# Squares of the centred rows taken from on-chip memory, a reordered start, and column means on TensorE

### Which function is being tuned?

```
x = data                                   # 16384 x 4096, f32
x = x + LN( LN(x) @ (W * blockmask(mask)).T )    # W 4096 x 4096, mask by 32 x 32 blocks
x = x + LN( lora_ffn( LN(x) ) )                  # base_W 4096 x 4096 and 28 experts of rank 8, top 2
LN(z) = (z - mean(z)) / sqrt(var(z) + 1e-5)      # over the last axis
blockmask = (sum of the 32 x 32 block of mask) > 0
```

### Which lines change?

- The extra pass over x for the variance is gone. ScalarE squares half a centred tile of `xT` (128 x 2048, bf16) and writes the squares with the block index innermost; VectorE sums groups of 16 neighbours into 128 bf16 numbers per partition; eight tiny products of TensorE per four tiles (`sv`) sum over the partitions.
- The mask is applied to the first columns alone, half by half; their column sums are 32 products of TensorE with a matrix of ones (before: 14 additions of VectorE in f32), and the mean's share is corrected on VectorE in the accumulator of each tile (`c_cr`) in place of in the weights.
- The order of the first two jobs is changed: tile t+1 of job 0 now stands beside tile t of job 1, after a stretch of filling products on ones that waits for mask pieces 4 to 7 (`w0`). The spreading products of a mean stand inside the product before them.
- Job 2 is loaded, masked and multiplied in two halves of 128 columns; loads of the mask have three buffers for pieces 8 to 31, and are put in another order among the weights; stores of narrow results have eight buffers.

```diff
-FIRST = """k0 0.0 n0 1.0 n1 2.0 3.0 n2 0.1 4.0 n3 1.1 5.0 n4 2.1 6.0 n5 3.1 7.0 n6 4.1 8.0
-n7 5.1 9.0 n8 6.1 10.0 n9 7.1 11.0 n10 8.1 12.0 n11 9.1 13.0 n12 10.1 14.0 n13
-11.1 15.0 n14 12.1 n15 13.1 14.1 15.1 0.2 1.2 2.2 3.2 4.2 5.2 6.2 7.2 8.2 9.2
-10.2 11.2 12.2 13.2 14.2 15.2 0.3 1.3 2.3 3.3 4.3 5.3 6.3 7.3 8.3 9.3 10.3 11.3
-12.3 13.3 14.3 15.3""".split()
+FIRST = """k0 0.0 n0 w0 0.1 1.0 n1 2.0 1.1 n2 3.0 2.1 n3 4.0 3.1 n4 5.0 4.1 n5 6.0 5.1 n6
+7.0 6.1 n7 8.0 7.1 n8 9.0 8.1 n9 10.0 9.1 n10 11.0 10.1 n11 12.0 11.1 n12 13.0
+12.1 n13 14.0 13.1 n14 15.0 14.1 n15 15.1""".split()
+MEAN_INSIDE = 13
...
+            yield "fill", None, [0]
         elif word[0] == "n":
             yield "mn", None, [int(word[1:])]
         else:
             t, c = word.split(".")
             yield "a", JA[int(c)], [int(t)]
+    yield "a", JA[2], G0
+    yield "a", JA[2], G1
+    for t in ALL:
+        yield "a", JA[3], [t]
+    n = 0
     for job in JA[4:9]:
         for sub in job.subs:
             yield "a", job, sub
+            n += 1
+            if n % 3 == 0 and n <= 12:
+                yield "sv", None, [n // 3 - 1]
     for sub in JA[9].subs[:2]:
         yield "a", JA[9], sub
     n = 0
...
-SQUARES = {58 + n: n for n in range(4 * NT)}
+SQUARES = {65 + 12 * (n // 8) + n % 8: n for n in range(2 * NT)}
+SUM_UNIT = units_of("sv")
+
+
+def mask_buffers():
+
+    used, last, out = [0] * 3, {}, []
+    for q in range(8, 64):
+        b = (q - 8) % 3 if q < 32 else q % 2
+        used[b] += 1
+        out.append((b, used[b], last.get(b)))
+        last[b] = q
+    return out
+
+
+MASK = mask_buffers()
...
-    def vx(n):
-        return misc[:, SLOT + (n % 2) * 2048:SLOT + (n % 2 + 1) * 2048].bitcast(F32)
+    def sq(n):
+        return misc[:, SLOT + (n % 2) * 2048:SLOT + (n % 2 + 1) * 2048]
+
+    def sqsum(n):
+        return junk[:, (n % 8) * 128:(n % 8 + 1) * 128]
 
     def mpiece(q):
         if q < 8:
             return xT[:, 8 * D + q * 2048:8 * D + (q + 1) * 2048]
-        return reg[:, (q % 2) * 2048:(q % 2 + 1) * 2048]
-
-    wsum = reg[:, 0:1024].bitcast(F32)
-    whi = reg[:, 1024:1280]
-    wlo = reg[:, 1280:1536]
-    cwb = reg[:, 2048:2560].bitcast(F32)
+        b = MASK[q - 8][0]
+        if b == 2:
+            return misc[:, 8960:11008]
+        return reg[:, b * 2048:(b + 1) * 2048]
+
+    cwb = misc[:, 8448:8960].bitcast(F32)
...
             first_half(1)
             token_rows(0)
-            token_rows(1)
             mask_of(4, 4)
             columns(1)
-            for t in range(2, NT - 2):
+            for t in range(1, NT - 3):
                 token_rows(t)
-            mask_of(8, 2)
+            mask_of(8, 1)
+            token_rows(NT - 3)
+            mask_of(9, 1)
             token_rows(NT - 2)
             token_rows(NT - 1)
+            columns_half(2, 0)
             mask_of(10, 2)
-            columns(2)
-            mask_of(12, 4)
-            columns(3)
-            mask_of(16, 8)
+            columns_half(2, 1)
+            mask_of(12, 2)
+            columns_half(3, 0)
+            mask_of(14, 2)
+            columns_half(3, 1)
+            mask_of(16, 3)
             a_piece(JA[4], 0)
+            mask_of(19, 5)
             a_piece(JA[4], 1)
-            mask_of(24, 8)
+            mask_of(24, 4)
             a_piece(JA[5], 0)
-            made = 32
-            for j in range(5, len(JA)):
-                if made < NPIECE:
-                    mask_of(made, 8)
-                    made += 8
-                a_piece(JA[j], 1)
-                if j + 1 < len(JA):
-                    a_piece(JA[j + 1], 0)
+            mask_of(28, 9)
+            a_piece(JA[5], 1)
+            mask_of(37, 10)
+            a_piece(JA[6], 0)
+            mask_of(47, 1)
+            a_piece(JA[6], 1)
+            mask_of(48, 15)
+            a_piece(JA[7], 0)
+            mask_of(63, 1)
+            a_piece(JA[7], 1)
+            for job in JA[8:]:
+                a_piece(job, 0)
+                a_piece(job, 1)
...
-            sy.wait_ge(c_nm, 1)
-            for n in range(4 * NT):
-                t, c = n // 4, n % 4
-                if n >= 2:
-                    sy.wait_ge(c_xv, n - 1)
-                sy.dma_start(vx(n), x_ap[t * 128:(t + 1) * 128,
-                                         c * 1024:(c + 1) * 1024]
-                             ).then_inc(s_vx[n % 2], 16)
...
+            def mean_product(t, n):
+
+                pe.wait_ge(c_dg, t + 1)
+                wait_bank(pe, n)
+                pe.matmul(bank(n)[:, 0:128], ones[:], diag[:, 0:128],
+                          start=True, stop=False)
+                pe.matmul(bank(n)[:, 0:128], ones[:], diag[:, 128:256],
+                          start=False, stop=True).then_inc(c_mn, 1)
+
             gated = None
...
                 elif kind == "cw":
 
                     pe.wait_ge(c_on, 1)
-                    pe.wait_ge(c_ws, 1)
+                    w = wslot(0)
+                    for k in range(KC):
+                        if k % 16 == 0:
+                            pe.wait_ge(c_wm, masked_at(0, k // 16))
+                        ins = pe.matmul(bank(u)[:, 0:NW], ones[:],
+                                        w[:, k * C0W:k * C0W + NW],
+                                        start=(k == 0), stop=(k == KC - 1))
+                    ins.then_inc(c_cw, 1)
+                    u += 1
+                elif kind == "fill":
+
+                    for q in range(4, 8):
+                        pe.wait_ge(s_me[q], 16)
+                        for _ in range(230 if q == 7 else 24):
+                            pe.matmul(bank(BANKS - 1)[:, 0:128], ones[:], ones[:],
+                                      start=True, stop=True)
+                elif kind == "a" and job is JA[HALVED]:
+
+                    w = wslot(HALVED)
+                    for h in range(2):
+                        pe.wait_ge(c_wm, masked_at(HALVED, h))
+                        for i, t in enumerate(tiles):
+                            if h == 0:
+                                token_ready(kind, t)
+                                wait_bank(pe, u + i)
+                            for k in range(KC):
+                                z = (h * KC + k) * HW
+                                ins = pe.matmul(bank(u + i)[:, h * HW:(h + 1) * HW],
+                                                lhsT(t, k), w[:, z:z + HW],
+                                                start=(k == 0), stop=(k == KC - 1))
+                            if h == 1:
+                                ins.then_inc(c_mm, 1)
+                    u += len(tiles)
+                elif kind == "mn":
+
+                    if order[at - 1][1] is not JA[1]:
+                        mean_product(tiles[0], u)
+                    u += 1
+                elif kind == "sv":
+
+                    b = tiles[0]
+                    pe.wait_ge(c_qs, 8 * (b + 1))
                     wait_bank(pe, u)
...
+                    for i in range(4):
+                        for h in range(2):
+                            ins = pe.matmul(bank(u)[:, i:i + 1], sqsum(2 * i + h),
+                                            ones[:, 0:1], start=(h == 0),
+                                            stop=(h == 1))
+                    ins.then_inc(c_qm, 1)
...
             def squares(n):
 
-                if n == 0:
-                    sc.wait_ge(c_ma, 16)
-                    sc.wait_ge(c_nm, 1)
+                t, h = n // 2, n % 2
+                if h == 0:
+                    sc.wait_ge(c_cd, t + 1)
+                if n >= 2:
+                    sc.wait_ge(c_qs, n - 1)
                 else:
-                    sc.wait_ge(c_xv, n)
-                wait_use(sc, s_vx, n)
-                sc.activation(junk[:], vx(n), AF.Square, bias=S("nm0", n // 4),
-                              accum_out=S("xv", n)).then_inc(c_xv, 1)
+                    wait_mask(sc, 31)
+                sc.activation(
+                    sq(n).rearrange("p (z k) -> p k z", k=KC // 2, z=128),
+                    slot(t)[:, 2048 * h:2048 * (h + 1)].rearrange(
+                        "p (k z) -> p k z", k=KC // 2, z=128),
+                    AF.Square).then_inc(c_qa, 1)
...
+                        if job is JA[0]:
+                            sc.wait_ge(c_cr, t + 1)
+                        else:
+                            sc.wait_ge(c_mm, m)
...
-            def column_sums(h):
-
-                s3 = wsum.rearrange("p (a n) -> p a n", a=2, n=NW)
+            def first_masked(h):
+
                 v.wait_ge(s_n[0] if h else s_wa, 16)
-                for k in range(16 * h, 16 * h + 16, 2):
-                    w2 = first[:, k:k + 2, 0:NW]
-                    if k == 0:
-                        continue
-                    vw()
-                    vf(v.tensor_tensor(s3, first[:, 0:2, 0:NW] if k == 2 else s3,
-                                       w2, ALU.add))
+                vw()
+                for b in range(8):
```

(212 more changed lines are left out.)

32 lines of the change are left out of this document (8 added, 24 removed).

### What did one profiled run look like?

The page is one execution under the profiler, slowest core; times in us unless marked ns, Lnnn a source line. Parts: engine busy times, 40 slices in busy tenths (PEclk is TensorE's granted clock), DMA queues, the critical chain, the costliest instruction groups (busy, mean ns, idle before and its releaser), DMA issues.

```text
span 2064.6 us, 28141 instructions; the slowest of 8 cores (2049.9 to 2064.6 us)
## 1 busy us (share of the span) xinstructions
PE 1929.8 (93%) x10562; PEld 1012.6 (49%) x10562; DVE 761.6 (37%) x1537; ACT 534.3 (26%) x1401; POOL 88.4 (4%) x170
## 2 busy tenths in 40 slices
PE   0696999999989599999999999999999999999996
PEld 0585885444434244444474445444446444444442
DVE  6574433432233318776158664000005332100055
ACT  0223213424323231223221223221111111111244
POOL 3100000000000000000000000000000000000000
PEclk9898999999999899999999999999999999999998
DMA  9998999999899966997758995545419999835595
GB/s 155 170 169 129 156 152 191 201 196 203 168 178 205 186 176 231 221 228 193 177 104 230 248 258 145 107 100 104 84 36 179 266 245 242 237 78 135 111 277 227
DMA packets 95606, 366.46 MB, mean 177 GB/s; under 512 B 10736, under 2 KB 45552, under 8 KB 77168
## 3 DMA queue, kind: packets, MB, share of 16 engines
q0 software_dynamic: 23904, 167.47, 49.2%
q1 hardware_dynamic: 32400, 165.72, 24.8%
q10 hardware_dynamic: 39168, 31.47, 4.9%
HBM read 450.30 MB, written 81.79 MB: 258 GB/s over the span
## 4 chain that ended last, share of the span: by engine, by line
PE 74%; DMA 15%; DVE 7%; issue 2%; another core or an unknown queue 1%; ACT 1%; DVEq 0%; POOL 0%; SPq 0%; ACTq 0%; POOLq 0%
PE ps L797 68%; DMA reg<-mk 6%; DMA x1s<-xT 4%; PE ps L774 3%; PE ps L809 3%; DVE xT L1140 2%; DMA misc<-wt 1%; DMA ring<-wtw 1%; DMA ring<-wtn 1%; DVE ring L1002 1%; PE ps L761 1%; DVE bst L1144 1%; DVE misc L1136 1%; DVE msum L977 1%
## 5 line engine op out<-in xcount | busy, mean ns | idle before, releaser
L797 PE MATMUL ps<-ring,xT 128*128 128x512 bf16 (+1 forms) x7552 | 1496.9, 358 | 44.0 <-DVE ring L1002 43.3
L797 PEld LDWEIGHTS ps<-ring,xT 128*128 128x128 bf16 x7552 | 739.2, 98 | 772.2 <-issue 52.8
L919 ACT ACTIVATE evs<-ps 128x512 bf16<-128x512 f32 (+1 forms) x272 | 147.8, 543 | 1074.9 <-PE ps L809 584.9
L797 PE MATMUL ps<-misc,xT 128*128 128x257 bf16 (+1 forms) x1024 | 177.2, 334 | 26.6 <-DMA xT<-xp 16.1
L977 DVE TENSOR_REDUCE msum<-reg 128x2 f32<-128x2048 bf16 x52 | 118.8, 2286 | 164.6 <-DMA reg<-mk 164.6
L921 ACT ACTIVATE ps<-ps 128x512 f32<-128x512 f32 (+1 forms) x288 | 155.8, 541 | 0.0
L797 PEld LDWEIGHTS ps<-misc,xT 128*128 128x128 bf16 x1024 | 102.5, 100 | 98.0 <-issue 27.8
L1002 DVE TENSOR_SCALAR ring<-ring,bm 128x512 bf16<-128x512 bf16 (+1 forms) x264 | 74.1, 359 | 192.3 <-DMA ring<-wtw 176.9
L797 PE MATMUL ps<-xT 128*128 128x512 bf16 x640 | 142.4, 379 | 0.0
L1170 DVE COPY sst<-ps 128x28 f32<-128x28 f32 x16 | 3.0, 186 | 343.3 <-PE ps L774 343.2
L847 ACT ACTIVATE junk<-misc,sst 128x1024 bf16<-128x1024 f32 x64 | 73.5, 1148 | 215.2 <-DMA misc<-x 202.6
(11 more groups left out here) (107 smaller groups left out, 682.0 us busy)
## 6 DMA issues: line engine op xcount, KB each, us to landing
misc<-x SPq DMA_DIRECT2D x128, 512.0 KB, 10.0
ring<-bw POOLq DMA_DIRECT2D x25, 2048.0 KB, 15.1
ring<-wtw POOLq DMA_DIRECT2D x15, 2048.0 KB, 24.3
reg<-mk POOLq DMA_DIRECT2D x56, 512.0 KB, 9.5
y<-misc SPq DMA_DIRECT2D x24, 1024.0 KB, 12.5
xT<-xp POOLq DMA_DIRECT2D x32, 512.0 KB, 78.6
xT<-stga SPq DMA_DIRECT2D x16, 1024.0 KB, 12.3
x1s<-xT SPq DMA_DIRECT2D x16, 1024.0 KB, 17.1
```

Source lines behind the costliest of these rows:

```text
L797: ins = pe.matmul(b[:, 0:ow], lhsT(t, k), w[:, (k - k0) * sw:(k - k0) * sw + ow], start=(k == 0), stop=(k == KC - 1 and not low))
L919: sc.activation(out, p, AF.Copy, accum_out=acol[:, col:col + 1])
```

### How fast was the old version?

| | before |
|---|---|
| device time, median of 3 (us) | 2069.86 |
| the profiled execution: its time / span of its slowest core (us) | 2066.18 / 2064.6 |
| TensorE busy | 1929.8 us, 93% |
| VectorE busy / ScalarE busy | 761.6 us, 37% / 534.3 us, 26% |
| software DMA queue (cast loads) | 167.47 MB, 49.2% of 16 engines' span |
| hardware DMA queue 1 | 165.72 MB, 24.8% |
| mean granted TensorE clock, 8 cores | 0.980 to 0.985 |

### What did the forecast say?

The prediction took TensorE to bound the kernel except where it runs dry. From 2070 us it took 21 (start), 25 (middle) and 3 (fewer restarts at a low clock), giving about 2021 us, 2004 to 2044 in 8 of 10 cases.

### What happened to the run time?

Change in run time: +2.4%.

The changed kernel took 2117.87 us (median), the kernel before 2068.98 us on the same chip: ratio 1.0236, interval 1.0213 to 1.026, slower by 2.4%. The ratios leave out executions that a disturbance of the chip had slowed, but the medians of 2117.87, 2068.98 and, further down, 2022.92 us each count one such execution and would be 2117.26, 2068.1 and 2022.2 us without it.

The account below looks back on a forecast made before the run.

Parts of the forecast that it names:

- ScalarE's squares cost about what they did, 73.5 us: In the middle: ScalarE's squares were to take about their old 73.5 us, off the path.
- both additions: Added work, held to be off the path: VectorE's sums of 32 half tiles, about 73 us, and ScalarE's squares, 73.5 us.
- The start: First columns of weights, up to the third and its 128-column products: net gain of about 21 to 22 us.
- the 179.0 us: At the start: end of the first two columns read from the chain; expected at about 182 us after the change.
- a hole of 29 us before the third: At the start: TensorE's gap between 179.0 and 207.94 us, of which 26 us were to go.
- the products of 128 columns cost 4 us: At the start: 1,024 products of 128 columns take 61 us where 512 of 256 took 57, so 4 us back.
- The middle: Between 600 and 700 us: the 28 us that TensorE lacks nearly vanish, a gain of 25 us.
- the second read of x: In the middle: ScalarE waited 202.6 us for this read; with it gone, masks can be read ahead in its place.
- The other side: Strongest way to a slower result: new holes of 50 us give 2072 us; slower had a chance of 0.04.
- the ways that were named: VectorE waits for ScalarE's squares and holds up masks, or a spread write of several times 2.3 us holds up evictions.

### Why was the prediction wrong?

The forecast was 2021 us, faster by 2.3%, with a chance of 0.64 for faster by over 2%. The time was 2117.87 us, slower by 2.4%, which had a chance of 0.04.

- **Main cause.** ScalarE wrote the squares of a half tile 16 bf16 elements apart and took 8.872 us for 2,048 columns, 283.9 us in all. With the write in plain order alone it took 1.910 us, and the kernel 0.9797 of the time before (2022.92 us) in place of 1.0236. That is the whole distance between gain and loss.
- **The step that failed** was "ScalarE's squares cost about what they did, 73.5 us", off the path. It was carried over from an instruction that read 1,024 f32 columns and wrote them in order. Of what the diff changed about the squares, the write with gaps was the part that no row of the kernel before could price. The term was 283.9 us, 210 us more than assumed; with the plain write it was 61.1 us, and the step would have held.
- **How it came onto the path.** That both additions are off the path was argued from VectorE's share (31 of 100 us) and not from ScalarE's time per unit, one tile by 512 columns. A unit of TensorE takes 7 us; eviction and square together took 10.5 us, for eight units in every twelve. ScalarE fell over 20 us behind, and since TensorE must wait for the sums once per four tiles, it stood four times, 87.3 us together. With that wait taken out, 56.2 us still came back, as full banks (28.7 us) and as weights masked late by VectorE (27.5 us), at a ratio of 1.0099. With plain writes repeated until ScalarE was held for 9.06 us a half tile, the ratio was 1.0269 (1.0182 to 1.0356): ScalarE's time alone is enough for the loss, without a disturbance of others.
- **The start came near for other reasons than forecast.** Forecast were 21 to 22 us: the first two columns of weights (256 of W each) end 3 us later than at 179.0 us, a hole of 29 us before the third shrinks by 26, and the products of 128 columns cost 4 us. The wide jobs began at 303.0 us in place of 321.5 us, 18.5 us earlier, but not so. The 179.0 us came from the chain of waits, which at that point no longer follows TensorE. In the kernel before, TensorE worked on the first two columns until 195.7 us, and the hole was 12.20 us. The change ended them 6.4 us earlier, at 189.3 us, and removed the 12.20 us; from there to the wide jobs both kernels took about the same, 113.7 and 113.6 us, so the halved products cost nothing that shows. A hole put too large and a gain before it that was not seen nearly cancelled, which was luck. Which of the changes to the start gave what, no run shows.
- **The middle was right but for the squares.** Forecast: 28 us without work almost vanish. With the plain write no wait was left there, 417.89 of 420 us busy at clock 1.00. With the scattered write the old hole is gone too, and the new ones are three times as large: the stretch took 464 us for 398.5 us. The forecast gave the second read of x as the reason; the loads of the mask were also put in another order, and no run tells the two apart.
- **Sum.** From the two traces: 18.5 us gained at the start, 65.5 us lost in the wide jobs, about 4 us more after them whose cause was not looked for, together the 51 us by which the profiled spans differ (2115.7 and 2064.6 us).
- **The other side was named, and priced too low.** A write of squares of several times 2.3 us, with 50 us of new holes, was said to give 2072 us, a time still within 2%. The holes were 87.3 us, and they also lowered the clock granted in the stretch from 0.97 to 0.90. They were waits for the sums themselves, while late masks and evictions, the ways that were named, came up only once that wait was taken out. The chance of 0.04 for slower by over 2% was too small, since nothing in the profile spoke to the price of such a write.

### What carries over to other kernels?

When work is moved to another engine, price it by its access pattern and not only by its size: a bf16 write with gaps can cost ScalarE more than four times a plain one. Compare the helper's time per unit, evictions included, with TensorE's time per unit, for the burst in which it comes and not as a share of the span. If an order must be changed between two engines, measure both sides: here VectorE's read with gaps of 256 bytes cost 1.4 us a half tile more than a plain one, and ScalarE's write with gaps of 32 bytes 7 us more. Before a hole is read from a chain of waits, look at the engine's own timeline: the chain can have left that engine, as it had here, where 29 us in the chain were 12.20 us without work.

### What did the runs show of the hardware?

- ScalarE, 2,048 columns bf16 from one on-chip memory tile to another: 1.91, 2.50, 4.80, 9.35, 8.87 and 9.23 us with writes 1, 2, 4, 8, 16 and 32 elements apart. From 2 apart on, the cost about doubles with the distance up to 16 bytes and is flat from there; it fits 4.3 to 4.9 ns for each change to another 16 bytes.
- VectorE's sum over 16 of 2,048 bf16 elements: 2.286 us in order, 3.660 us when the 16 lie 256 bytes apart; at that distance ScalarE's price for a write was not measured, at 64 bytes it was 9.23 us.
- An eviction right behind a scattered write has a record of 0.88 us (at 405.74 us) in place of 0.58 us behind a plain one. It begins 0.46 us before the square's record ends, where behind a plain write it is 0.10 us, so most or all of the difference lies under the square, and no slower eviction is shown.
